# Output projection in 14 tiles of 128 tokens from a ring of heads, batch loop unrolled, in a gated cross-attention block

**Profiler page.** One profiled execution on the slowest core, in us unless ns is written; L12 is line 12 of the kernel. 1 busy time (PEld: TensorE's weight loads), 2 busy tenths in 40 slices (PEclk: granted clock), 3 DMA queues, 4 the chain that ended last, 5 costly groups with the idle time before them and its releaser, 6 DMA issues.

```text
span 1034.8 us, 18568 instructions
## 1 busy us (share of the span) xinstructions
PE 1020.8 (99%) x6887; PEld 836.3 (81%) x6887; DVE 717.4 (69%) x1155; ACT 576.1 (56%) x1117; POOL 310.9 (30%) x289
## 2 busy tenths in 40 slices
PE   6999999999999999999999999999999999999998
PEld 5878778878877887887877787777788888998888
DVE  6599988887997897888799687879434323343342
ACT  5668476567457647656745764466546433455520
POOL 5444543445335344344533534344000000000000
PEclk9999999999999999999999999999999999999999
DMA  6402001200300300120030020132430000200111
GB/s 199 137 1 78 1 1 37 78 1 0 113 0 0 111 2 0 39 73 0 0 113 0 0 76 0 36 93 61 150 122 21 1 1 21 102 1 21 41 61 42
DMA packets 32231, 47.53 MB, mean 46 GB/s; under 512 B 2617, under 2 KB 11849, under 8 KB 32185
## 3 DMA queue, kind: packets, MB, share of 16 engines
q1 hardware_dynamic: 32132, 46.87, 14.6%
q10 hardware_dynamic: 53, 0.04, 0.0%
HBM read 39.56 MB, written 7.34 MB: 45 GB/s over the span
## 4 chain that ended last, share of the span: by engine, by line
PE 95%; DVE 3%; DMA 1%; issue 1%; ACT 0%; SPq 0%; DVEq 0%
PE work L531 40%; PE work L690 14%; PE score L703 14%; PE heads_out L640 10%; PE score L614 9%; PE score L546 2%; PE heads_out L652 1%; PE score L960 1%; PE work L857 1%; DVE top L1502 1%; DMA vals<-in_L_xattn_Wkv 1%; DVE on L1586 1%; DVE probs L1538 1%; PE maxes L627 0%; PE heads_out L531 0%
## 5 line engine op out<-in xcount | busy, mean ns | idle before, releaser
L2017 POOL TENSOR_TENSOR dsum<-dsum,probs 128x448 f32<-128x448 f32 (+1 forms) x186 | 220.5, 1185 | 14.6
L531 PE MATMUL work<-wv,xT 128*128 128x512 f32 (+2 forms) x768 | 185.8, 397 | 0.5 <-DVE kst L1551 0.5
L531 PEld LDWEIGHTS work<-wv,xT 128*128 128x128 f32 (+2 forms) x768 | 137.8, 183 | 37.5 <-issue 2.3
L531 PE MATMUL work<-xT,wk 128*128 128x512 f32 (+3 forms) x708 | 166.8, 387 | 0.0
L690 PE MATMUL work<-zT,wf 128*128 128x512 f32 (+1 forms) x768 | 164.1, 364 | 0.0
L1099 ACT ACTIVATE probs<-score 128x448 f32<-128x448 f32 (+2 forms) x256 | 119.2, 549 | 69.7 <-PE score L614 69.7
L690 PEld LDWEIGHTS work<-zT,wf 128*128 128x128 f32 x768 | 131.5, 189 | 23.0 <-issue 0.7
L531 PEld LDWEIGHTS work<-xT,wk 128*128 128x128 f32 x708 | 129.3, 188 | 24.5 <-DVE qst L1556 0.4
L1538 DVE TENSOR_TENSOR probs<-probs,maxes 128x1792 f32<-128x1792 f32 x64 | 128.4, 2017 | 1.1
L2014 POOL TENSOR_TENSOR dsum<-probs 128x448 f32<-128x448 f32 x31 | 35.7, 1150 | 275.8 <-ACT probs L1105 275.8
L703 PE MATMUL score<-hT,wp 128*128 128x512 f32 (+1 forms) x576 | 117.4, 354 | 0.0
(11 more groups left out here) (209 smaller groups left out, 1336.4 us busy)
## 6 DMA issues: line engine op xcount, KB each, us to landing
xin<-in_ctx SPq DMA_DIRECT2D x28, 256.0 KB, 4.0
neuron<-in_L_ffn_W_fc SPq DMA_DIRECT2D x16, 256.0 KB, 3.1
neuron<-in_L_ffn_W_proj SPq DMA_DIRECT2D x16, 256.0 KB, 3.2
xin<-in_ctx SPq DMA_DIRECT2D x14, 238.0 KB
xin<-in_x SPq DMA_DIRECT2D x14, 224.0 KB, 6.9
zt<-x_scratch SPq DMA_DIRECT2D x3, 1024.0 KB, 5.4
fin<-x_scratch SPq DMA_DIRECT2D x3, 1024.0 KB, 5.6
out<-fin SPq DMA_DIRECT2D x10, 256.0 KB, 2.1
```

The costliest lines, as they stand in the source:

```text
L531: mm = pe.matmul(bank, lhs(i, k), rhs(j, k), start=(n == 0), stop=(n == len(passes) * chunks - 1))
L2017: pool.tensor_tensor(total[0:ROWS[t]], total[0:ROWS[t]], tile(t), ALU.add).then_inc(dchain if t < TILES - 1 else dsum_done, 1)
```

**Timings so far.**

| | us |
|---|---|
| median of 3 runs (lowest, highest) | 1036.13 (1036.07, 1037.49) |
| the profiled execution | 1036.59 |
| its span in the trace | 1034.8 |
| PE busy in the span | 1020.8 (99%) |
| DVE, ACT, POOL busy | 717.4, 576.1, 310.9 |
| mean granted clock of PE, share of full | 0.998 |

**Reference program.**

```python
def xattn(x, latents):                       # x: (8, 750, 512), latents: (8, 224, 512)
    xn, ln = layernorm(x, gm, bm), layernorm(latents, gl, bl)
    q = ln @ Wq
    k, v = split(concatenate([xn, ln], axis=-2) @ Wkv)
    q, k, v = heads(q), heads(k), heads(v)
    sim = einsum('bhid,bhjd->bhij', q / scale, k)
    sim = sim - max(sim, axis=-1)
    out = einsum('bhij,bhjd->bhid', softmax(sim), v)
    return merge_heads(out) @ Wout           # the output projection

x = x + tanh(g_xattn) * xattn(ctx, layernorm(x))
x = x + tanh(g_ffn) * ffn(layernorm(x))      # relu squared, five steps of a spiking neuron
```

**Change tried.** The 8 x 224 = 1792 tokens are 14 tiles of 128. The heads of a batch are now stored in a ring of 384 columns, token b x 224 + l at column (b x 224 + l) modulo 384: columns 0 to 255 are `oT`, 256 to 383 the first 128 columns of `offsets`. The output projection takes a tile in the turn that follows the batch that fills it: `OUT_AFTER` gives none for batch 0's turn, tile 0 in batch 1's, 1 and 2, 3 and 4, 5 and 6 in the turns of batches 2 to 4, tile 7 in batch 5's, 8 and 9 in batch 6's, 10 and 11 in the last batch and 12 and 13 at its end. `heads_hi` and `heads_lo` issue one instruction per piece of the ring that a batch touches: 1, 3, 2, 2, 2, 2, 3, 1 for batches 0 to 7. The loops over the batches are unrolled on all engines. `load_z(0)` waits for tile 11. Three of the four turns of a batch's query maxima change their place on PE: for pair 1 both transposes come sooner, for pair 2 `max_rows` comes later where a turn has one tile, for pair 0 `max_rows` comes later. On DVE and ACT some steps change places with it.

```diff
+    OUT_TILES = B * L // P
+    RING = 3 * P
+    OUT_AFTER = [range((b - 1) * L // P if b else 0, b * L // P) for b in range(B + 1)]
+    OUT_SLOT = {i: i - tiles[0] for tiles in OUT_AFTER for i in tiles}
...
+        def ring(at):
+            return (oT, at) if at < 2 * P else (offsets, at - 2 * P)
+        def ring_pieces(b):
+            pieces, lo = [], 0
+            while lo < L:
+                at = (b * L + lo) % RING
+                hi = min(L, lo + (2 * P if at < 2 * P else RING) - at)
+                pieces.append((lo, hi, *ring(at)))
+                lo = hi
+            return pieces
...
+            sp.wait_ge(wo_mm, OUT_AFTER[NA - 1][-1] + 1)
             load_z(0)
-            residual(NA - 2, False)
+            residual(NA - 1)
...
-                    elif n < 2 and after_out:
-                        pe.wait_ge(x1_done[n], b)
+                    elif n < 2 and after_out and n < len(OUT_AFTER[b - 1]):
+                        pe.wait_ge(x1_done[n], OUT_COUNT[OUT_AFTER[b - 1][n]] + 1)
...
             def turn(b):
                 transposes(b + 1, 0)
-                out_projection(b - 1, 0, behind=(kq_done, b * 12 + 11))
+                out_projection(b, 0, behind=(kq_done, b * 12 + 11))
                 transposes(b + 1, 1)
                 max_transposes(b, 2)
-                out_projection(b - 1, 1, behind=(kq_done, b * 12 + 11))
-                max_rows(b, 2)
-                keys_queries(b + 1, 0, (0,), after_out=True)
+                if len(OUT_AFTER[b]) > 1:
+                    out_projection(b, 1, behind=(kq_done, b * 12 + 11))
+                    max_rows(b, 2)
+                    keys_queries(b + 1, 0, (0,), after_out=True)
+                else:
+                    keys_queries(b + 1, 0, (0,), after_out=True)
+                    max_rows(b, 2)
...
             def batch(b, first=False):
                 values(b, 4)
                 values(b, 5)
+                max_transposes(b, 1)
                 keys_queries(b, 2, (2,))
-                max_transposes(b, 1)
+                max_rows(b, 1)
                 values(b, 6)
-                max_rows(b, 1)
                 values(b, 7)
...
                 scores(b + 1, 1, 0)
+                values(b + 1, 2)
                 max_rows(b + 1, 0)
-                values(b + 1, 2)
                 values(b + 1, 3)
...
-            with pe.Fori(1, NA - 1) as b:
+            for b in range(1, NA - 1):
                 batch(b)
...
-                act.activation(oT[:, 0, p, 0:L], on32[:, :], ACT.Identity,
-                               bias=shift[:, 2, p, 0:1]).then_inc(ohi_done, 1)
+                for lo, hi, store, at in ring_pieces(b):
+                    ins = act.activation(store[:, 0, p, at:at + hi - lo], on32[:, lo:hi], ACT.Identity,
+                                         bias=shift[:, 2, p, 0:1])
+                ins.then_inc(ohi_done, 1)
...
                 kq_hi_parts(b, 2, 2)
-                group_variances(0)
                 exponentials(b, 2)
                 exponentials(b, 3)
+                group_variances(0)
+                copy_scores(b, 2, 0, 1)
                 group_norm(0)
-                copy_scores(b, 2, 0, 1)
                 kq_hi_parts(b, 3, 0)
...
                 query_maxima(b, 1)
-                group_moments(0)
                 subtract(b, 2)
...
                 latent_values(b, 7)
+                group_moments(0)
                 normalise(b, 0)
...
                 kq_lo_parts(b, 2, 2)
+                subtract(b, 2)
                 latent_values(b, 6)
-                subtract(b, 2)
+                subtract(b, 3)
                 latent_values(b, 7)
-                subtract(b, 3)
...
+                query_maxima(b, 3)
                 heads_lo(b, 1)
-                query_maxima(b, 3)
...
                 normalise(b, 3)
-                subtract(b + 1, 0)
                 folds(b + 1, 1, 1)
                 heads_lo(b, 3)
+                subtract(b + 1, 0)
                 subtract(b + 1, 1)
```

More of the change, by code:

```diff
@@ L91, in flamingo_block @@
     assert 4 * P + 2 * CT == T and CT <= P and XS + KEYS + XO <= XW and HALF == 4 * P and D == 512
+    assert all(len(tiles) <= 2 for tiles in OUT_AFTER) and OUT_TILES * P == B * L
     assert 0 < LAST_TG <= TG // 2 and DC == 4 and LAST_TG % P == 0 and GROUPS == 4
@@ L413, in refill, with residual @@
                         load_tile(b + 1, t)
-            def residual(b, last):
-                for i in range(2):
-                    sp.wait_ge(x1_done[i], b + 2)
-                    n = OUT_ROWS[i]
-                    rows = x1_dram.rearrange("(b r) d -> b r d", b=B)[b, i * P:i * P + n, :]
-                    sp.dma_start(rows, xres[0:n, i, :]).then_inc(x1_out[i], 16)
-                    sp.wait_ge(x1_out[i], b * 16 + 16)
-                    if not last:
-                        load_residual(b + 1, i)
+            def residual(b):
+                for i in OUT_AFTER[b]:
+                    s, n = OUT_SLOT[i], OUT_COUNT[i]
+                    sp.wait_ge(x1_done[s], n + 1)
+                    sp.dma_start(x1_dram[i * P:(i + 1) * P, :], xres[:, s, :]).then_inc(x1_out[s], 16)
+                    sp.wait_ge(x1_out[s], n * 16)
+                    if n < len(SLOT_TILES[s]):
+                        load_residual(SLOT_TILES[s][n])
             def load_weight(i, w, at):
@@ L505, in _ @@
                 load_piece(n)
-            residual(NA - 1, True)
+            residual(NA)
             load_fin(0)
@@ L584, in values @@
                     if after_out:
-                        pe.wait_ge(x1_done[t - 4], b + 1)
+                        pe.wait_ge(x1_done[t - 4], OUT_COUNT[OUT_AFTER[b][t - 4]] + 1)
                     pe.wait_ge(v_done, b * VF + (t - 1))
@@ L654, in totals, with out_projection @@
                 mm.then_inc(pv_done, 1)
-            def out_projection(b, *parts, bank=work, behind=None):
-                for i in parts:
-                    if i == 0:
-                        pe.wait_ge(o_done, b * PAIRS + PAIRS)
+            def out_projection(b, *slots, bank=work, behind=None):
+                for k in slots:
+                    if k >= len(OUT_AFTER[b]):
+                        continue
+                    i = OUT_AFTER[b][k]
+                    pe.wait_ge(o_done, ((i + 1) * P - 1) // L * PAIRS + PAIRS)
                     if behind is not None:
                         done, n = behind
-                        pe.wait_ge(done, n + i)
-                    n = OUT_ROWS[i]
-                    product(bank[i][0:n, :], lambda m, p: oT[:, m, p, i * P:i * P + n],
+                        pe.wait_ge(done, n + k)
+                    store, at = ring(i * P % RING)
+                    product(bank[k][:, :], lambda m, p: store[:, m, p, at:at + P],
                             lambda k, p: wo[:, k, p, :], PAIRS).then_inc(wo_mm, 1)
@@ L814, in last_batch @@
                 down(0, 0)
-                out_projection(b, 0, 1, bank=(heads_out, maxes))
+                out_projection(b + 1, 0, 1, bank=(heads_out, maxes))
                 for j in range(1, UPS - LAG):
@@ L1025, in first_group @@
                 for i in range(2):
-                    pe.wait_ge(x1_done[i], NA + 1)
+                    pe.wait_ge(x1_done[i], len(SLOT_TILES[i]) + 1)
                 group_transposes(1)
@@ L1439, in _ @@
             batch(0, first=True)
-            with act.Fori(1, NA - 1) as b:
+            for b in range(1, NA - 1):
                 batch(b)
@@ L1641, in lo_chunks, with gated_residual @@
                     ins.then_inc(xlo_done, 1)
-            def gated_residual(b, i, bank=work):
-                dve.wait_ge(wo_mm, b * 2 + (i + 1))
-                dve.wait_ge(res_in[i], b * 16 + 16)
-                n = OUT_ROWS[i]
-                dve.scalar_tensor_tensor(xres[0:n, i, :], bank[i][0:n, :], gate[0:n, 0:1],
-                                         xres[0:n, i, :], ALU.mult, ALU.add).then_inc(x1_done[i], 1)
+            def gated_residual(b, *slots, bank=work):
+                for k in slots:
+                    if k >= len(OUT_AFTER[b]):
+                        continue
+                    i = OUT_AFTER[b][k]
+                    dve.wait_ge(wo_mm, i + 1)
+                    dve.wait_ge(res_in[k], OUT_COUNT[i] * 16)
+                    dve.scalar_tensor_tensor(xres[:, k, :], bank[k][:, :], gate[:, 0:1],
+                                             xres[:, k, :], ALU.mult, ALU.add).then_inc(x1_done[k], 1)
             def group_moments(g):
@@ L1878, in _ @@
             batch(0, first=True)
-            with dve.Fori(1, NA - 2) as b:
+            for b in range(1, NA - 2):
                 batch(b)
@@ L2099, in _ @@
             batch(0, False, first=True)
-            with pool.Fori(1, NA - 1) as b:
+            for b in range(1, NA - 1):
                 batch(b, False)
```

41 lines of the change are left out of this document (23 added, 18 removed).

**Forecast.** TensorE, 99% busy, was taken to bound the kernel: tiles -5.7, one-tile turns +3.2, boundary +6.9, batch 0 +1.2, last batch +1.0 make +6.6, so 1042.7 us. Range 1035.8 to 1049; the forecast's own bounds 1037 to 1048.

**Effect.** Slower: a run takes 0.92% more time than it did.

The changed kernel takes 1045.97 us (median of 4 runs, 1044.95 to 1046.21); the kernel before, on the same chip, 1036.57 (4 runs, 1036.07 to 1037.49). The ratio is 1.0092, with a 95% interval of 1.008 to 1.0105: 9.4 us slower, where +6.6 was forecast. The profiled execution has a span of 1044.0 us against 1034.8, so 9.2 us have to be found in the trace.

A forecast was written before the change was run, and what follows sets the result against it.

The forecast's parts named there:

- What bounds the kernel: Whole kernel: TensorE busy 99% of the span, most leads of the engines feeding it under 1 us.
- Turns of one tile: Turns of batches 1 and 5: PE waits for the gated residual, then for the folds; +3.2 us together (2.4 to 4.0).
- the first wait: At keys_queries(b+1, 0) in a one-tile turn: PE waits 0.55 to 0.6 us for the gated residual to free the bank.
- The boundary's even part: Batch boundaries: late max_rows delays ACT's copy, so values(b+1, 5) waits; +5.1 us without held-up pieces.
- The pieces beside POOL: heads_lo(b, 2) on DVE during POOL's denominators: six extra pieces in batches 1 to 5 lose 0.3 each, +1.8 us (0 to 6.9).
- The row of 0.56: Profile row before the change: heads_lo(b, 2) at 295.52 beside POOL took 0.56 us, read as escaping most of the lock.
- the row of 0.76: Profile row before the change: heads_lo(b, 2) in batch 0 took 0.76 us, against a median of 0.45, a 0.3 loss.
- Rival 3: At heads_lo(b, 2): every extra piece waits for a whole POOL instruction, 1.2 us six times; +12.0, 1048.1 us, chance 0.15.
- Batch 0: max_rows(0, 1) waits 1.4 us for DVE's query maxima, 0.2 taken back later; +1.2 us (0.5 to 1.4).
- The last batch: Later moments delay ACT's group_norm and kq_hi_parts(b, 3, 0), through the folds to scores(b, 3, 1); +1.0 us (0.3 to 1.6).
- Unrolling, residual DMAs, waits on `wo_mm`: Unrolled loops, residual DMAs moved with their tiles on SP, and heads_hi's wait on `wo_mm`: edits with no price.
- Rivals 1 and 2: First: boundary wait does not come, 1035.8 us, chance 0.11; second: only the tiles count, 1030.4 us, chance 0.12.

The follow-up runs named there:

- second bank run: Changed kernel; in batches 1 and 5 the one tile uses the second bank and keys_queries(b+1, 0) no longer waits for the gated residual; ratio 1.0092.
- the pieces in the other order: Changed kernel; the two pieces of heads_lo(b, 2) in reverse order in batches 2 to 5; ratio 1.0096.
- the fastest kernel: Changed kernel with old order of pairs 0 and 1, group_norm(0) and group_moments(0) sooner, folds before normalise in one-tile turns, heads_lo pieces sorted short first; 1033.61 us, ratio 0.998.
- the half of pair 0: Changed kernel with only VectorE's subtract(b+1, 0) put back right behind normalise(b, 3), TensorE's late max_rows(b+1, 0) kept; ratio 1.0058.
- the three edits together: Sorted-pieces, old-order kernel; in one-tile turns, tile in second bank, folds before normalise, copy_scores(b, 3, 0..1) before exponentials(b, 4); ratio 0.9981 against the kernel before the change.

**Why the prediction came out as it did.**

- **What bounds the kernel.** Right: PE was at 99%, its leads were under 1 us, and nearly all that the change did was done to those leads. With 2 x 2.85 us for the tiles the steps add up to 9.1 of the 9.2 us.
- **Turns of one tile.** Right in place and nearly in size: 3.4 against 3.2. The second bank run shows that the first wait need not be priced at all: what counts is when the folds end.
- **The boundary's even part.** 4.7 against 5.1, with the chain that was named (row of the maxima, subtraction, exponentials, copy, values(b+1, 5)). One thing was missing: `subtract` behind the folds and heads_lo ends at the same moment as PE's late row (398.81 and 398.86 in batch 3), so the chain has two heads. Putting one of them back moved the wait into the scores and left its size.
- **The pieces beside POOL: the step that failed.** "Between them I take 0.3" laid the loss of two rows over six pieces, which gave 1.8 us; the runs show 3.4, all in three batches. The row of 0.56 had not escaped the hold-up, as the prediction has it: it met a POOL instruction near its end, and the row of 0.76 met one halfway (122.50 to 123.14, loss 0.32). The extra pieces arrive at another point than the rows from which they were priced: the piece ahead of them has just been let go at the end of one POOL instruction, so they come at the start of the next. There they either go first and lose nothing (batches 3 and 5), or lose 0.89 to 0.96 (1.16 for 0.28, 1.14 for 0.25, 1.26 for 0.31), after which the next maxima meet POOL too (1.06 us in batch 2, 0.71 in batch 3); each of the three came out at 1.06 to 1.30 us at the boundary. The bounds, 0 and 1.15, were near the two real outcomes; a mean of rows that arrive elsewhere gave neither.
- **Rival 3** went too far the other way, six times where it was three times, because I took the lock to fall on every piece. The Trainium skill, "SBUF — State Buffer", section "SBUF: two separate sides", says that whichever of the two engines starts first has the port pair for its whole instruction. The traces agree: the pieces that come second end behind POOL's instruction, and where a piece was first, POOL's took 1.31 us in place of 1.14. It follows that the outcome hangs on a few hundredths of a microsecond, as the pieces in the other order show.
- **Batch 0.** 1.6 against 1.2. The wait was right (1.4 up to attend(0, 0)); "0.2 of it is taken back later" was wrong, 0.3 more was lost between attend(0, 1) and attend(0, 2). In the trace they are one wait of 0.30 us at 104.80, in keys_queries(1, 1), for DVE's low part of the queries. They go away with the old order of pair 1 (24.07) and stay when pair 0 alone is put back (24.40).
- **The last batch.** 1.5 against 1.0, on the path that was named: group_norm starts when copy_scores ends, and kq_hi_parts(b, 3, 0) starts at 691.25, which is 1.0 late once the 7.8 us are taken off by which attend(7, 0) is later than before. But this lateness meets PE at two places, where one was priced: max_transposes(b, 2) waits for DVE's row maxima (0.56 idle, 0.73 from attend to attend), and then the second half of scores(b, 3) for the folds (0.76 idle, 0.79). Putting group_norm ahead, with the moments sooner, gave 1.35 back. The two edits were tried together only.
- **Unrolling, residual DMAs, waits on `wo_mm`.** Unrolling at nothing is shown. For the other two no PE wait appears in the trace after; they were not tried alone.
- **Rivals 1 and 2** fell: the boundary wait came, and its race was not close to being saved by straight-line code (distances unchanged to 0.05 us).

The forecast was thus 2.8 us short, and 1.6 of it is the pieces; the rest is batch 0 and the last batch, less 0.4 at the boundary's even part, and small change.

**What to carry to other kernels.**

Where two engines share a resource by whole instructions, read from the trace how far into the other's instruction a short one arrives, and price it at what is left of that (here start and loss added up to 0.95 of 1.15 us). Behind one that was held up the next arrives at the edge between two, where both outcomes are possible, nothing or nearly a whole instruction: price both, never their mean. Where waits stand in series on one chain, look for the last one and price that alone: taking away an earlier one moves the time, as the bank, the half of pair 0 and the three edits together showed. And a saving on the busiest engine counts only in the slots where what feeds it has a lead: of 5.7 us of matmuls 2.1 could be kept here, after the order had been left alone.

**What the runs showed of the hardware that was not expected.**

- Splitting a heads_lo is nearly free by itself (three pieces of batch 1 take 0.25, 0.35 and 0.28 us where POOL rests, starting 0.16 and 0.27 apart), but beside POOL every piece is one more chance to be held up. The first piece there is 0.28 or 0.29 us longer than alone in batches 1 to 6 (0.63 for 0.34, 0.59 for 0.31), because it starts 0.66 or 0.67 us into a POOL instruction in each of them; it ends 0.05 (32 columns) to 0.22 us (192) after that instruction.
- An idle time as the waits view gives it is not the price of a wait: 0.38 shown was 0.60 from start to start and 0.79 over the stretch.
- The prologue varies by itself: attend(0, 0) starts at 70.26 us in the run with the old order of pairs 0 and 1, and at 67.82 in the fastest kernel, though no edit lies ahead of it in which the two differ. Spans of single profiles are therefore good to some 2 us only, and distances between groups to some 0.05.
